# Moving small jobs of an attention kernel from VectorE to GpSimd and ScalarE

## The edit

- The reciprocals of the row sums (`invert`) move from VectorE to GpSimd, as a power of -1.
- The residual sum of attn and ffn: ScalarE reads the projection from PSUM and adds the bias, GpSimd adds the result to `stream`. It was one VectorE instruction.
- The rows of v for conv and ffn are copied out by ScalarE. Their bias is no longer added: at set-up two small matmuls multiply it with the projection's weights, and it enters through the projection's bias.
- The three-tap mix: ScalarE makes the two shifted products, GpSimd adds them. The layer norm's variance is read by ScalarE, and GpSimd adds epsilon.
- The order of heads, the weights by which VectorE's passes are spread over the steps, the start of the epilogues (one step later) and the earliest step of a fetch are changed too.

```diff
@@ -36,11 +36,11 @@
 COLS = ("gn_w", "gn_b", "conv_qb", "conv_kb", "conv_pb", "attn_pb",
-        "pos_w0", "pos_w1", "pos_w2", "pos_b", "ffn_qb", "ffn_kb", "ffn_pb")
-ORDER = ["conv"] * 15 + ["attn"] * 8 + ["conv"] * 11 + ["ffn", "attn", "attn", "conv"] * 6 + ["ffn", "attn", "conv"] * 60
+        "pos_w0", "pos_w1", "pos_w2", "pos_b", "ffn_qb", "ffn_kb", "ffn_pb", "conv_vb", "ffn_vb")
+ORDER = ["conv"] * 14 + ["attn"] * 8 + ["conv"] * 12 + ['ffn', 'attn', 'conv', 'attn'] * 6 + ["ffn", "attn", "conv"] * 60
 LAG = 2
...
@@ -109,7 +109,7 @@
     g = s // TILES
-    return 0.35 + {"conv": 1.2, "attn": 0.9, "ffn": 2.1}[HEAD[g].kind]
+    return 0.6 + {"conv": 1.2, "attn": 0.8, "ffn": 1.6}[HEAD[g].kind]
 
...
@@ -254,14 +254,13 @@
 
-def v_steps(engine):
-    return (("project_v", 0, 1, ((engine, "v_out", 0, READ),)), ("project_v", 1, 1, ((engine, "v_out", 1, READ),)))
+V = (("project_v", 0, 1, (("act", "v_out", 0, READ),)), ("project_v", 1, 1, (("act", "v_out", 1, READ),)))
 
     ("centre", 1, 1, (("act", "centred_out", 1, READ),)),
-    ("variance", None, 1, (("dve", "variance_out", None, READ), ("pool", "rsqrt", None, 1.4), ("pool", "diagonals", None, 1.5))),
+    ("variance", None, 1, (("act", "variance_out", None, READ), ("pool", "variance_eps", None, 1.4), ("pool", "rsqrt", None, 1.41), ("pool", "diagonals", None, 1.5))),
     ("scale", 0, 3, (("act", "scale_out", 0, READ), ("pool", "rescale", 0, 1.9))),
...
@@ -329,10 +328,12 @@
         chain.order = len(epilogues)
+        chain.added = sum(c.kind != "conv" for c in epilogues.values())
         epilogues[kind, image] = chain
-        engine = "act" if kind == "conv" else "dve"
-        beats = EPILOGUE[:2] + tuple((name, half, gap, ((engine, "residual", half, READ),)) for name, half, gap, _ in EPILOGUE[2:])
-        _, end, spots = place(chain, beats, turn_step(g) + 1)
+        add = () if kind == "conv" else ("residual_added",)
+        beats = EPILOGUE[:2] + tuple((name, half, gap, (("act", "residual", half, READ),)
+                                      + tuple(("pool", job, half, READ + 0.1) for job in add)) for name, half, gap, _ in EPILOGUE[2:])
+        _, end, spots = place(chain, beats, turn_step(g) + 2)
         chain.ready = spots[2] + 1
...
@@ -366,7 +367,8 @@
         begun, end, _ = place(chain, PROLOGUE[kind], clock)
-        assert end <= need, (kind, image, begun, end, need)
+        assert end <= need + FETCH - 3, (kind, image, begun, end, need)
+        chain.end = end
         clock = int(end) + 1
...
@@ -376,8 +378,8 @@
 for _b in HEAD:
-    _s = max(first_pass(_b) - FETCH, TILES * (_b.g - STACKS + 1))
-    assert _s <= first_pass(_b) - 3
+    _s = max(first_pass(_b) - FETCH, TILES * (_b.g - STACKS + 1), PROLOGUES[_b.kind, _b.image].end + 0.01)
+    assert _s <= first_pass(_b) - 2.9
     LOADS.setdefault(_s, []).append(_b)
...
@@ -408,13 +410,15 @@
     [(begin, name, b, u, 0) for begin, _, b, name, u in PASSES]
-    + [(turn_step(b.g) + READ + 0.05, "invert", b, 0, 0) for b in HEAD]
     + STEPS["dve"])
-POOL_ORDER = by_slot([(turn_step(b.g) + READ + 0.1, "normalise", b, 0, 0) for b in HEAD] + STEPS["pool"])
+POOL_ORDER = by_slot(
+    [(turn_step(b.g) + READ + 0.05, "invert", b, 0, 0) for b in HEAD]
+    + [(turn_step(b.g) + READ + 0.1, "normalise", b, 0, 0) for b in HEAD]
+    + STEPS["pool"])
 SYNC_ORDER = by_slot([(s, "fetch", b, 0, 0) for s in LOADS for b in LOADS[s]] + STEPS["sp"])
 
-def program(nc, x_in, wqkv_in, wproj_in, vbias_in, cols_in, cf_in, cb_in, out):
+def program(nc, x_in, wqkv_in, wproj_in, cols_in, cf_in, cb_in, out):
     with ExitStack() as ctx:
...
@@ -620,8 +628,28 @@
 
+            def invert(b, _):
+                pool.wait_ge(rows_ready, b.g + 1)
+                nc.gpsimd.tensor_tensor(inv_sum[:, b.g % 2, :], rows[:, b.g % 2, :, D], neg_one[:], ALU.pow).then_inc(inv_ready, 1)
+            def residual_added(c, half):
+                pool.wait_ge(residual_out, 2 * c.added + half + 1)
+                x = stream[:, c.image, columns(half)]
+                nc.gpsimd.tensor_tensor(x, x, mix_t[:, columns(half)], ALU.add).then_inc(stream_ready, 1)
+            def convolve_others(c, _):
+                pool.wait_ge(own_made, 3 * c.image + 2)
+                nc.gpsimd.tensor_tensor(mixed[:, 1:T], mixed[:, 1:T], squared[:, 1:T], ALU.add).then_inc(convolved, 1)
+                pool.wait_ge(own_made, 3 * c.image + 3)
+                pool.wait_ge(convolved, 2 * c.image + 1)
+                nc.gpsimd.tensor_tensor(mixed[:, 0:T - 1], mixed[:, 0:T - 1], centred[:, 0:T - 1], ALU.add).then_inc(convolved, 1)
+            def variance_eps(c, _):
+                pool.wait_ge(var_read, c.norm + 1)
+                nc.gpsimd.tensor_scalar(rstd_t[:, 0, :], rstd_t[:, 0, :], EPS[c.kind], None, ALU.add).then_inc(var_eps, 1)
             def rsqrt(c, _):
-                pool.wait_ge(var_read, c.norm + 1)
+                pool.wait_ge(var_eps, c.norm + 1)
                 nc.gpsimd.tensor_tensor(rstd_t[:, 1, :], rstd_t[:, 0, :], neg_half[:], ALU.pow).then_inc(rstd_made, 1)
...
@@ -709,15 +736,19 @@
                 if c.order:
-                    act.wait_ge(proj_ready, 2 * c.order)
+                    act.wait_ge(stream_ready, 2 * c.order)
                 nc.scalar.activation(mix_t[:, columns(half)].rearrange("p (m c i) -> p c m i", c=GROUPS, i=RUN),
                 act.wait_ge(proj_ready, c.half(half))
-                nc.scalar.activation(stream[:, c.image, columns(half)], side[:], ACT.Identity, bias=conv_pb[:], scale=2.0 ** -0.5)\
-                    .then_inc(stream_ready, 1)
+                if c.kind == "conv":
+                    nc.scalar.activation(stream[:, c.image, columns(half)], side[:], ACT.Identity, bias=proj_b[:, 0:1],
+                                         scale=2.0 ** -0.5).then_inc(stream_ready, 1)
+                else:
+                    nc.scalar.activation(mix_t[:, columns(half)], side[:], ACT.Identity, bias=proj_b[:, c.n:c.n + 1])\
+                        .then_inc(residual_out, 1)
 
...
@@ -734,6 +765,10 @@
 
+            def variance_out(c, _):
+                act.wait_ge(var_ready, c.norm + 1)
+                nc.scalar.activation(rstd_t[:, 0, :], side[:, 0:2 * TILES:2], ACT.Copy).then_inc(var_read, 1)
             def scale_out(c, half):
...
@@ -744,6 +779,8 @@
                 nc.scalar.activation(mixed[:], normed[:], ACT.Identity, bias=col("pos_b"), scale=own_w[:]).then_inc(own_made, 1)
+                nc.scalar.activation(squared[:, 1:T], normed[:, 0:T - 1], ACT.Copy, scale=col("pos_w0")).then_inc(own_made, 1)
+                nc.scalar.activation(centred[:, 0:T - 1], normed[:, 1:T], ACT.Copy, scale=col("pos_w2")).then_inc(own_made, 1)
 
...
@@ -806,10 +843,13 @@
             nc.vector.memset(o_acc[:], 0.0).then_inc(set_up, 1)
-            dve.wait_ge(consts_loaded, 96)
-            nc.vector.tensor_scalar(conv_pb[:], col("conv_pb"), 2.0 ** -0.5, None, ALU.mult).then_inc(set_up, 1)
+            dve.wait_ge(consts_loaded, 80)
+            nc.vector.tensor_copy(proj_b[:, 1:2], col("attn_pb")).then_inc(set_up, 1)
+            dve.wait_ge(bias_ready, 1)
+            nc.vector.tensor_scalar(proj_b[:, 0:1], side[:, 0:1], col("conv_pb"), 2.0 ** -0.5, ALU.add, ALU.mult).then_inc(set_up, 1)
+            nc.vector.tensor_scalar(proj_b[:, 2:3], side[:, 2:3], col("ffn_pb"), None, ALU.add).then_inc(set_up, 1)
             nc.vector.tensor_scalar(own_w[:], col("pos_w1"), 1.0, None, ALU.add).then_inc(set_up, 1)
-            dve.wait_ge(set_up, 6)
+            dve.wait_ge(set_up, 9)
 
...
@@ -851,10 +891,6 @@
 
-            def invert(b, _):
-                dve.wait_ge(rows_ready, b.g + 1)
-                nc.vector.reciprocal(inv_sum[:, b.g % 2, :], rows[:, b.g % 2, :, D]).then_inc(inv_ready, 1)
             linked = [0]
...
@@ -862,11 +898,6 @@
                     dve.wait_ge(gn_link, linked[0])
-            def residual(c, half):
-                x = stream[:, c.image, columns(half)]
-                dve.wait_ge(proj_ready, c.half(half))
-                nc.vector.scalar_tensor_tensor(x, side[:], col(f"{c.kind}_pb"), x, ALU.add, ALU.add).then_inc(stream_ready, 1)
 
...
@@ -891,27 +922,7 @@
 
-            def variance_out(c, _):
-                dve.wait_ge(var_ready, c.norm + 1)
-                nc.vector.tensor_scalar(rstd_t[:, 0, :], side[:, 0:2 * TILES:2], EPS[c.kind], None, ALU.add).then_inc(var_read, 1)
-            def convolve_others(c, _):
-                dve.wait_ge(own_made, c.image + 1)
-                link(nc.vector.scalar_tensor_tensor(mixed[:, 1:T], normed[:, 0:T - 1], col("pos_w0"), mixed[:, 1:T],
-                                                    ALU.mult, ALU.add))
-                nc.vector.scalar_tensor_tensor(mixed[:, 0:T - 1], normed[:, 1:T], col("pos_w2"), mixed[:, 0:T - 1],
-                                               ALU.mult, ALU.add).then_inc(convolved, 1)
-            def v_out(c, half):
-                dve.wait_ge(v_ready, c.half(half))
-                if c.image >= 2:
```

(64 more changed lines are left out.)

## What the kernel has to compute

```python
# layer "conv": group norm, attention over all 1024 positions, residual
xn = _group_norm(x2, gn_w, gn_b)
qkv = einsum('oc,bct->bot', qkv_w, xn) + qkv_b
weight = softmax((q * scale) . (k * scale))
h = proj_w @ (weight . v) + proj_b
x = (x2 + h) / np.sqrt(2.0)
t = _to_tokens(x)
# layer "attn": layer norm over channels, causal attention, residual
t = t + _L1_attn_ref(_ln_t(t), ...)          # ctx @ w_proj.T + b_proj
# layer "ffn": layer norm, three-tap convolution over positions, top-16 attention, residual
y = _ln_t(t)
y = y + conv3(y, pos_w) + pos_b              # one filter of 3 taps for each channel
q, k, v = split(y @ qkv_w.T + qkv_b)
_, idx = top_k(q * scale . k, 16)            # of 1024 keys, for each query
attn = softmax over the 16 keys picked
t = t + (attn . v_sel) @ wo_w.T + wo_b
```

## Where the time went without the edit

| | |
|---|---|
| time, median of 3 runs | 3939.44 us (3933.48 to 3941.12) |
| profiled execution: its time | 3936.23 us |
| profiled execution: its span | 3934.4 us |
| TensorE matmul busy | 3230.3 us (82%) |
| VectorE (DVE) busy | 3512.2 us (89%) |
| ScalarE (ACT) busy | 2511.0 us (64%) |
| GpSimd (POOL) busy | 388.5 us (10%) |
| chain that ended last | DVE 52%, PE 30%, issue 10%, ACT 8% |

### Its profile

The page is one execution under the profiler, slowest core; times in us unless marked ns, Lnnn a source line. Parts: engine busy times, 40 slices in busy tenths (PEclk is TensorE's granted clock), DMA queues, the critical chain, the costliest instruction groups (busy, mean ns, idle before and its releaser), DMA issues.

```text
span 3934.4 us, 67265 instructions
## 1 busy us (share of the span) xinstructions
PE 3230.3 (82%) x26256; PEld 1366.9 (35%) x26256; DVE 3512.2 (89%) x4853; ACT 2511.0 (64%) x4289; POOL 388.5 (10%) x365
## 2 busy tenths in 40 slices
PE   6999988888988888888888888888787877777777
PEld 2334333333333333333333333333333333333323
DVE  4756588888999999999989999999999999999996
ACT  4786767566766767666676666666665655554444
POOL 1020212001110101110010100101010100010000
PEclk9999999999999999999999999999998889886767
DMA  2220212001020101101011100101001100001000
GB/s 92 82 99 26 89 57 85 25 25 49 21 94 17 57 25 47 61 21 57 17 58 57 49 25 21 63 17 57 25 29 46 47 19 22 17 17 33 22 1 6
DMA packets 76443, 165.17 MB, mean 42 GB/s; under 512 B 8928, under 2 KB 9312, under 8 KB 76128
## 3 DMA queue, kind: packets, MB, share of 16 engines
q1 hardware_dynamic: 75264, 159.42, 12.1%
q10 hardware_dynamic: 864, 1.45, 0.1%
HBM read 81.14 MB, written 79.69 MB: 41 GB/s over the span
## 4 chain that ended last, share of the span: by engine, by line
DVE 52%; PE 30%; issue 10%; ACT 8%; DMA 0%; POOL 0%; ACTq 0%; SPq 0%; DVEq 0%; POOLq 0%
DVE picked L829 12%; DVE picked L837 10%; DVE rowmax L818 10%; DVE best L822 9%; DVE next_best L833 8%; PE score L942 7%; PE o_acc L987 6%; PE score_t L968 6%; ACT p_exp L683 3%; ACT unpicked L688 2%; PE side L1053 1%; PE side L1048 1%; ACT qstack L693 1%; PE side L1007 1%; PE score_t L974 1%
## 5 line engine op out<-in xcount | busy, mean ns | idle before, releaser
L683 ACT ACTIVATE p_exp<-score_t 128x512 f32<-128x512 f32 (+3 forms) x2816 | 1516.8, 568 | 793.8 <-PE score_t L974 534.1
L942 PE MATMUL score<-kstack,qstack 96*128 96x512 bf16 (+3 forms) x2816 | 890.3, 392 | 536.9 <-DVE picked L829 277.8
L968 PE MATMUL score_t<-qstack,kstack 98*128 98x512 bf16 (+3 forms) x2816 | 1069.3, 395 | 99.1 <-ACT p_exp L683 86.2
L818 DVE TENSOR_REDUCE rowmax<-score 128x1 f32<-128x1024 f32 (+7 forms) x1024 | 994.0, 977 | 172.4 <-PE score L942 99.8
L987 PE MATMUL o_acc<-p_exp,v 128*17 128x256 f32 (+4 forms) x12288 | 930.6, 377 | 0.0
L688 ACT ACTIVATE unpicked<-picked 128x1024 bf16<-128x1024 f32 x512 | 539.7, 1054 | 155.7 <-DVE picked L837 154.6
L822 DVE MAX8 best<-score 128x8 f32<-128x1024 f32 x512 | 625.1, 1221 | 3.0 <-PE score L942 2.7
L833 DVE MAX8 next_best<-picked 128x8 f32<-128x1024 f32 x512 | 622.2, 1215 | 0.0
L829 DVE MATCH_REPLACE8 picked<-best,score 128x1024 f32<-128x1024 f32 x512 | 621.3, 1213 | 0.0
L837 DVE MATCH_REPLACE8 picked<-next_best,picked 128x1024 f32<-128x1024 f32 x512 | 618.5, 1208 | 0.0
L942 PEld LDWEIGHTS score<-kstack,qstack 96*128 96x128 bf16 x2816 | 211.4, 101 | 887.3 <-DVE picked L829 362.3
(11 more groups left out here) (88 smaller groups left out, 1795.8 us busy)
## 6 DMA issues: line engine op xcount, KB each, us to landing
qstack<-q_rows SPq DMA_DIRECT2D x192, 192.0 KB, 2.7
kstack<-k_rows SPq DMA_DIRECT2D x192, 192.0 KB, 3.1
q_rows<-qparts SPq DMA_DIRECT2D x24, 768.0 KB, 3.5
k_rows<-kparts SPq DMA_DIRECT2D x24, 768.0 KB, 3.3
q_rows<-qparts SPq DMA_DIRECT2D x24, 512.0 KB, 4.5
k_rows<-kparts SPq DMA_DIRECT2D x24, 512.0 KB, 4.2
q_rows<-qparts SPq DMA_DIRECT2D x24, 256.0 KB, 4.8
k_rows<-kparts SPq DMA_DIRECT2D x24, 256.0 KB, 4.7
```

The source lines that it names most:

```text
L683: nc.scalar.activation(p_exp[:, s % RING, half * HALF + lo:(half + 1) * HALF], score_t[:, u % 2, lo:HALF], ACT.Exp, scale=SCALE[b.kind]).t ...
L818: nc.vector.reduce_max(rowmax[:, b.rank % 2, u:u + 1], flat[BUFFER[b.g, u][0]][:, 0:w], AX_X).then_inc(x_used, 1)
L942: ins = nc.tensor.matmul(dst[:, half, 0:w], q, kstack[0:ROWS, to, half * HALF:half * HALF + w], start=True, stop=not masked)
L968: ins = nc.tensor.matmul(dst[:, lo:HALF], k, qstack[0:ROWS_M, to, half * HALF + lo:(half + 1) * HALF], start=True, stop=not (diagonal or b ...
```

## On the chip

Change in run time: -2.2%.

| | before | after |
|---|---|---|
| time, median | 3938.95 us | 3851.23 us (3850.35 to 3853.5) |
| ratio | | 0.978, 95% interval 0.9763 to 0.9797 |
| span of the profiled execution | 3934.4 us | 3851.7 us |
| VectorE busy | 3512.2 us | 3439.2 us |
| ScalarE busy | 2511.0 us | 2548.5 us |

The span fell by 82.7 us. VectorE's busy time fell by 73.0 us, and its idle time by only 9.7 us (422.2 to 412.5 us), although 210 us of idle time had stood ahead of the instructions that left it.

What follows compares the result with a forecast made beforehand. VectorE was taken to bound the kernel where the change acts. Gains of 71 us work and 30 us idle time (101 us), 10 us early and 9 us in the tail, about 120 us, gave 3820 us, range 3765 to 3885 us.

Steps and rivals of the forecast that it cites:

- VectorE sets the pace and its removed work counts: Between 1100 and 3700 us VectorE bounds the kernel, busy 2488.9 of 2600 us, while TensorE and ScalarE have slack.
- 71 us of work removed from 1100 us on: In the middle stretch the diff takes 24.2 + 19.4 + 12.4 + 7.8 + 7.5 = 71 us of work off VectorE.
- Half of the 59 us of idle time that stood ahead of the removed instructions stays gone, 30 us: Middle stretch: of VectorE's 59 us idle, 30 us stays gone; the rest returns ahead of the next selection pass.
- nothing on VectorE waits for it directly: GpSimd, about 20% busy after the change, would have no VectorE instruction waiting directly for its results.
- 9 us gained in the tail: At the kernel's end, the reciprocals and residuals taken off VectorE would gain 9 us.
- 10 us gained in the first 1100 us: In the first 1100 us TensorE sets the pace and must fill most idle slots anyway, so only 10 us gained.
- Work added to the helpers: Some 65 us added on ScalarE; on GpSimd about 315 us of powers and some 75 us of residual and tap sums.
- The other side, 24 stops of 8 us of TensorE at image ends for about 3990 us: GpSimd's powers queue behind its long splits, TensorE stops, the gain is eaten; about 3990 us, chance of slower 0.07.
- the later epilogue: At the 24 image ends the turning of the mix starts one step later; elsewhere a reciprocal is wanted two heads later.
- the forecast's path: TensorE, in order, stands at image ends for the normalised mix and at new images for rows fetched late.

## Review

### Why the forecast of 3820 us was right in kind and too large by a third

**The cause.** The kernel went from 3938.95 to 3851.23 us because jobs left the full queue of VectorE and the schedule was fitted to that; neither does it alone. VectorE is nearly always busy from about 1100 us on, and over the same work (52 ffn selections, two thirds of the kernel) it works 59.0 us less and idles 19.8 us less, 78.8 of the 82.7 us by which the profiled execution is shorter. With the 192 reciprocals of row sums alone put back on VectorE the kernel took 3922.96 us, 72 us more. In the profiled execution only 17.8 us of this were more busy time of VectorE, and 50.9 us more idle time: it stood 179 us in all for ScalarE to bring the rows, holding up the passes behind them in its queue. The residual sums, the rows of v and the variance were not put back by themselves, so their parts are not known. And the moves pay only with the new schedule, which is the order of heads, the pass weights, epilogues one step later, and one step more between an ffn image's tap sums and its projections (this last edit is not in the diff as cut). With all jobs moved and the old order, weights and starts the kernel took 3927.47 us against 3937.53 before; with the new schedule and no job moved it took 3947.04 us.

**That VectorE sets the pace and its removed work counts: right.** The gain grows steadily once VectorE is full: 7.7 us by the eighth ffn head, 47 by the 28th, 70 by the 44th, 86.5 us by the sixtieth. TensorE's granted clock does not explain it: over that stretch it was 0.92 before and 0.91 after.

**71 us of work removed from 1100 us on: too large, it was 59 us.** The forecast added up recorded durations, and left out the variance reads (1.7 us). VectorE's instructions overlap at their ends: in the kernel before, a MAX8 of 1.22 us starts at 2000.20 us and the next instruction at 2001.34, 1.14 us later. Over the whole kernel the removed instructions are recorded with 106.7 us, while the busy time fell by 73.0 us; some 10 us of the difference is that those that stayed are recorded longer, the rest is overlap. For the reciprocal, recorded with 199 ns, putting it back added 17.8 us / 192 = 93 ns each. That is an estimate, since VectorE's busy time differed by up to 15 us between kernels with the same VectorE instructions. The Trainium skill, in "Perfetto Trace Analysis", section "Optimizing Scalar/DVE Operations", says of the data-access overhead that each VectorE instruction carries that its profiled latency is about twice the engine-busy time, as the write-acknowledgement half overlaps with the next instruction. The two figures of the short reciprocal, 199 and 93 ns, agree with that.

**Half of the 59 us of idle time that stood ahead of the removed instructions stays gone, 30 us: too large, it was 20 us.** The rest came back where the forecast said, ahead of the selection passes, for score tiles and for a freed picked buffer: VectorE's wait for the masks of ScalarE that free it went from 12.1 to 41.6 us, and that ahead of the first maxima from 1.6 to 16.1 us. What the forecast did not see is that the moved three-tap mix makes waits of its own. It took GpSimd at 20% busy (as measured) and said that nothing on VectorE waits for it directly. That is true of direct waits only. In the prologues of four ffn images VectorE first stands 2.63 us for a mask straight behind ScalarE's three tap passes. Then GpSimd's power and its tap sums hold TensorE's q projection (2.8 us), this holds ScalarE's copy of q (6.5 us), the mask stands behind that copy, and VectorE behind the mask: 5.1 us at a time. These eight waits make 31.0 of the 41.6 us. With the three-tap mix put back on VectorE no wait for a mask was over 1.8 us and the kernel took 3839.53 us, 12 us less than the change as it is, though VectorE is then busy 16.6 us more.

**9 us gained in the tail: wrong in sign, 3.8 us were lost.** Up to the last selection pass nothing was lost (a gain of 86.8 us there). Behind it VectorE has almost nothing left to do (3.1 us before, 1.2 us after), so the latency of the last head's steps counts, not the work taken off VectorE. The end of the last head, first in the kernel before, then in the changed kernel:

```profile
3922.07 0.20 DVE L856 RECIPROCAL inv_sum<-rows 128x8 f32<-128x8 f32 x1 [9.30 <-ACT rows L706]
...
3930.54 0.75 DVE L869 SCALAR_TENSOR_TENSOR stream<-side,cols,stream 128x512 f32<-128x512 f32 x1 [2.17 <-PE side L1007]
```

```profile
3835.70 1.63 POOL L633 TENSOR_TENSOR inv_sum<-rows,neg_one 128x8 f32<-128x8 f32 x1 [7.32 <-ACT rows L733]
...
3846.56 0.69 ACT L750 ACTIVATE mix_t<-side,proj_b 128x512 f32<-128x512 f32 x1 [2.17 <-PE side L1020]
3847.33 1.26 POOL L638 TENSOR_TENSOR stream<-stream,mix_t 128x512 f32<-128x512 f32 x1 [1.59 <-ACT mix_t L750]
```

The power takes 1.63 us where the reciprocal took 0.20 us, and ScalarE's copy and GpSimd's sum take 0.69 + 1.26 us where VectorE's one instruction took 0.75 us. A further 0.9 us came from TensorE: having stood 2.72 us for the mix instead of 1.25 us, it turned it in 1.09 and 1.11 us at a granted clock of 0.50 (the level of 1.2 GHz), against 0.63 and 0.66 us at 1.00 (2.4 GHz).

**10 us gained in the first 1100 us: about right, 7.7 us.** VectorE's work up to the eighth ffn head fell by 11.7 us and its idle time rose by 4.0 us. The idle time came back whole, as forecast, since TensorE sets the pace there (busy 946.5 of 1067 us): the waits of the row maxima for score tiles went from 148.8 to 261.4 us, while 114 us of waits for rows, projections, value rows and variances vanished.

**Work added to the helpers: right.** The forecast was about 315 + 75 us on GpSimd and some 65 us on ScalarE. GpSimd's busy time rose by 390.4 us. ScalarE's new copies and products are recorded with 63.2 us, and its busy time rose by 37.5 us.

**The other side, 24 stops of 8 us of TensorE at image ends for about 3990 us: the mechanism is real, the change mostly keeps it off.** The sum was wrong by itself: 24 x 8 = 192 us on top of 3820 give 4012 us. With only the two early starts put back (epilogue one step sooner, ffn projections one step sooner) TensorE stood 29.4 us for GpSimd's mix and 32.2 us for its tap sums, against 7.1 and 14.5 us, and the kernel took 3915.51 us. Even so it stayed below the time before. The forecast named the later epilogue as the reason why this should not happen, and that held. About half of that standing was for the tap sums at new images, which the forecast's path did not name. The forecast gave the new weights no value; with the old ones put back alone the kernel took 3889.01 us, and the row maxima waited 79.5 us for score tiles in the stretch of full VectorE instead of 27.7 us.

### What to carry to other kernels

When work leaves a full engine that runs in order, count what it adds to the union of busy time, not its recorded duration, and treat the waits that stood ahead of it as a separate term. How much of it comes back depends on the rest of the schedule: here 20 of 59 us stayed gone when all jobs left, and 51 us came back with the reciprocals alone. Follow each moved job through the queues of all engines that wait for its result: a slow helper at 20% busy can stop a full engine by way of two others. Slots, weights and start steps tuned for the old placement of the work have to move with it; here the moves alone gained 10 us, the new schedule alone lost 9 us, and both together gained 86 us.

### What the runs showed of the hardware

- GpSimd's power of 128x8 elements takes 1636 ns with exponent -1 and 1664 ns with -0.5; the 128x1 power beside it in the same kernel takes 550 ns. VectorE's reciprocal of 128x8 is recorded with 196 ns.
- GpSimd's doubled load, 388.5 to 778.9 us, did not slow VectorE: MATCH_REPLACE8 of 128x1024 took 1213 ns before and 1212 ns after, MAX8 1221 and 1222 ns. The Trainium skill, in "Perfetto Trace Analysis", section "Optimizing Scalar/DVE Operations", warns that moving work between these two might not help, since they share an SBUF read port that an instruction of VectorE which uses both ports holds for itself. For this kernel's selection passes the traces show no such cost.
- Over the same work TensorE's granted clock was 0.92 before and 0.91 after, so it carries no visible part of the gain. In the last epilogue, after a stand of 2.72 us, it was 0.50, and four 128x128 f32 matmuls took 1.09 us; after a stand of 1.25 us it was 1.00, and they took 0.63 us.
- The union of VectorE's busy time is not fixed by its instructions: with the same 4567 it was 3436.6 to 3451.3 us in four kernels that differ only in the schedule.
